# Five unread products on the tensor engine before one probability turn in each of seven groups

**Profiler page.** The page is one execution under the profiler, slowest core; times in us unless marked ns, Lnnn a source line. Parts: engine busy times, 40 slices in busy tenths (PEclk is TensorE's granted clock), DMA queues, the critical chain, the costliest instruction groups (busy, mean ns, idle before and its releaser), DMA issues.

```text
span 1081.5 us, 17178 instructions
## 1 busy us (share of the span) xinstructions
PE 871.0 (81%) x4656; PEld 582.2 (54%) x4656; DVE 767.0 (71%) x2687; ACT 556.5 (51%) x1744; POOL 408.7 (38%) x503
## 2 busy tenths in 40 slices
PE   6451299999469798888889888888888887987877
PEld 6331188888345455555555555555555555554555
DVE  3625367665457578779868878977986887876785
ACT  2622066656212266555556555655655655565761
POOL 3377643333431402613533253261344323233132
PEclk9965599999869999999999999999999999999997
DMA  9699758666220101111111120111002010110200
GB/s 260 238 354 363 265 209 290 246 237 226 80 47 1 32 10 21 41 25 19 23 37 19 24 48 13 22 34 35 18 14 47 13 28 13 21 23 8 40 9 11
DMA packets 140355, 93.66 MB, mean 87 GB/s; under 512 B 79866, under 2 KB 120292, under 8 KB 136292
## 3 DMA queue, kind: packets, MB, share of 16 engines
q1 hardware_dynamic: 135108, 82.06, 25.6%
q0 software_dynamic: 4096, 8.40, 2.6%
q10 hardware_dynamic: 1056, 2.10, 0.7%
HBM read 59.46 MB, written 33.06 MB: 86 GB/s over the span
## 4 chain that ended last, share of the span: by engine, by line
PE 41%; DVE 26%; POOL 12%; issue 10%; ACT 10%; DMA 2%; SPq 0%; DVEq 0%; ACTq 0%; POOLq 0%
POOL xs_dram L588 6%; PE U L1216 5%; ACT pr L834 5%; PE U L1220 5%; PE U L1217 5%; PE Y L1382 4%; PE M L1429 3%; DVE M L1151 3%; DVE xin L1049 3%; DVE h L1091 2%; DVE h_amax L1012 1%; DVE nmax L1151 1%; PE M L1424 1%; DVE h L1095 1%; DMA nat<-in_ctx 1%
## 5 line engine op out<-in xcount | busy, mean ns | idle before, releaser
L834 ACT ACTIVATE pr<-M,nmax 128x128 f32<-128x128 f32 x512 | 180.8, 368 | 75.6 <-DVE nmax L1151 66.6
L1151 DVE CUSTOM_DVE_ANT_0 M<-M,mneg 128x128 f32<-128x128 f32 x512 | 132.3, 319 | 17.8 <-PE M L1424 17.1
L1382 PE MATMUL Y<-h,w_f 128*128 128x512 f32 x256 | 139.6, 632 | 0.0
L839 ACT ACTIVATE pT<-M 128x512 f32<-128x512 f32 x121 | 72.6, 600 | 129.0 <-PE M L1429 128.9
L1216 PE MATMUL U<-xn_hi,w_hi 128*128 128x512 f32 x256 | 119.9, 468 | 4.0 <-DVE h L1095 2.1
L1091 DVE SCALAR_TENSOR_TENSOR h<-h,U 128x512 f32<-128x512 f32 x128 | 87.4, 683 | 35.2 <-ACT h L805 34.0
L1429 PE MATMUL M<-ident,pr 128*128 128x128 f32 x484 | 78.2, 285 | 35.9 <-ACT pr L834 24.0
L834 ACT ACTIVATION_READ_ACCUMULATOR pr<-M,nmax 128x1 f32 x512 | 105.9, 207 | 0.0
L805 ACT ACTIVATE h<-U 128x512 f32<-128x512 f32 x128 | 76.4, 597 | 56.2 <-PE U L1220 48.1
L1217 PE MATMUL U<-xn_hi,w_lo 128*128 128x512 f32 x256 | 103.3, 404 | 0.0
L1220 PE MATMUL U<-xn_lo,w_hi 128*128 128x512 f32 x256 | 103.1, 403 | 0.0
(11 more groups left out here) (373 smaller groups left out, 2027.1 us busy)
## 6 DMA issues: line engine op xcount, KB each, us to landing
wt<-w_dram SPq DMA_DIRECT2D x23, 1024.0 KB, 4.8
w_dram<-wt SPq DMA_DIRECT2D x8, 1024.0 KB, 8.7
xs_dram<-xr SPq DMA_DIRECT2D x1, 5888.0 KB, 20.8
ys_dram<-acc SPq DMA_DIRECT2D x12, 256.0 KB, 2.3
key_stack<-k_dram SPq DMA_DIRECT2D x192, 16.0 KB
wt<-k_dram SPq DMA_DIRECT2D x192, 16.0 KB
ys_dram<-part SPq DMA_DIRECT2D x11, 256.0 KB, 2.1
pr<-in_L_xattn_W SPq DMA_DIRECT2D x8, 256.0 KB, 6.4
```

What stands on the lines that cost most here:

```text
L834: done = nc.scalar.activation(pr[i % 2][:, c], bank[:, c], ACT.Exp, bias=nmax[i % 4][:, r:r + 1], scale=-1.0, accum_out=rsum[b % 2][:, HB ...
L839: nc.scalar.activation(pT[i % 2][:, :], bank[:, :], ACT.Copy).then_inc(emptied, 1)
L1151: ins = nc.vector.tensor_tensor_reduce(bank[:, c], bank[:, c], mneg[i // HB % 2][:, :], 1.0, BIG, ALU.add, ALU.min, nmax[i % 4][:, r:r + 1])
L1382: nc.tensor.matmul(Y[:, :], w2_f[:, e, cs], h32[i % 3][:, :], start=(c == 0), stop=(c == FC - 1)).then_inc(down_done, 1)
```

**Starting point.**

| what | value |
|---|---|
| median of 3 runs (lowest to highest) | 1086.97 us (1085.61 to 1089.36) |
| the profiled execution's own time | 1083.24 us |
| its span | 1081.5 us |
| PE busy | 871.0 us, 81% |
| DVE busy | 767.0 us, 71% |
| ACT busy | 556.5 us, 51% |
| mean granted TensorE clock | 0.935 |
| share of the chain of waits: PE, DVE, ACT | 41%, 26%, 10% |

**Computes.**

```python
x = x + tanh(g_xattn[0]) * moe_top2_of_8(layernorm(x), routed_by=ctx)
x = x + tanh(g_ffn[0])   * moe_top2_of_4(layernorm(x))      # h = silu(x@w1) * (x@w3); y = h@w2; gated sum
x = x + tanh(g_xattn[1]) * attention(layernorm(x), ctx, ctx, mask)  # 16 heads of 8
x = x + tanh(g_ffn[1])   * quantised_mlp(layernorm(x))      # blockwise fp4 quantising, 352 wide
...
scores = q @ k.T / sqrt(8);  p = softmax(scores);  attn = p @ v
```

**Patch.** Once a "back" of groups 0 to 6 has been issued, a flag is set. The first "pt" that comes after it issues five 128x512 products (fp32r, an identity times a weight tile) into the bank that this pt is about to fill, behind the wait for the bank and ahead of the wait for the probabilities. pt then overwrites them. Nothing reads them, and no other engine has a changed instruction.

```diff
 PLACED = {("gather", 1): -28.5}
+WARM = 5
...
+            boundary = False
             for what, i in pe_order:
                 step = (what, i)
                 if step in m_at:
                     bank, emptied, earlier = m_bank(step)
                     if earlier > 0:
                         pe.wait_ge(emptied, earlier)
+                if what == "back" and i < NG - 1:
+                    boundary = True
+                if what == "pt" and boundary:
+                    boundary = False
+                    for _ in range(WARM):
+                        nc.tensor.matmul(bank[:, :], ident_r[:, :], w1_hi[:, 0, :], start=True, stop=True)
                 if what in TAIL_EACH and i >= LAST_ROW * HB:
                     keep_clock(TAIL_EACH[what])
```

**After the run.** The edit saved 0.66% of the run time.

The changed kernel took 1079.06 us (median of 4 runs, 1078.36 to 1081.03), the kernel before 1086.29 us (median of 4, 1084.32 to 1089.36). The ratio is 0.9934, with a 95% interval of 0.9906 to 0.9961: faster by 0.7%, 7.2 us.

What follows compares the result with a forecast made beforehand. TensorE was taken as the limit except in the 1.69 us wait for ScalarE behind each back. 6.1 us saved less 0.7 gives -5.4, with 0.4 taken off; from 1086.97 that is 1082.0 us, range 1079.0 to 1087.0.

Steps and rivals of the forecast that it cites:

- A fall costs 1.4 to 1.6 us, four groups have one: about 6 us: Groups 2, 4, 5, 6, behind back: clock falls lengthen each group by 1.4 to 1.6 us; 6.1 us saved if all held.
- The products cost nothing in groups 1 to 6, since they fit into 1.69 us of idle time: Gap behind back, groups 1 to 6: five products take 1.15 us of 1.69 us idle, so the turn starts no later.
- 0.7 us more in group 0: Ahead of group 0's first turn: only 0.45 us idle, so the products add some 0.7 us, part on the path.
- The loss looks marginal, so 1.15 us more work should hold most of the four: Gaps behind back: groups 1 and 3 kept the clock, so 1.15 us more work should hold most of four falls.
- 0.4 us off for a fall that moves elsewhere, such as into the tail: Whole kernel: 0.4 us taken off the saving for a fall that stays or moves elsewhere, such as the tail.
- The opposite outcome, 1091 us, if the clock fell during the unread products: Seven gaps: products at 0.43 us each overrun by 0.5 us; about +4 us with group 0; slower by over 0.3%: 0.05.

**Why the prediction was right.**

Forecast: 1082.0 us, within 1079.0 to 1087.0, faster by more than 0.3%. Measured: 1079.06 us, 0.7% faster. The direction and the mechanism were right; that the time lies within the range, by 0.06 us, is luck (one of the four runs, 1078.36 us, is below it).

The main cause: TensorE's clock no longer falls from 2.4 to 1.2 GHz behind the waits around the turn of the summed mixture. In the 6 us that begin with the following probability turn, the kernel before was granted 0.72 to 0.77 of the clock in four of six groups, the changed kernel 1.00 in all six. With the five products in groups 0 to 3 alone, groups 1 to 3 had 1.00 and groups 4 to 6 had 0.72. With them in group 0 alone, five of six fell and the time was 1088.65 us, no better than before (1088.08); with them in groups 1 to 6 alone none fell, and it was 1078.54 us.

- *A fall costs 1.4 to 1.6 us, four groups have one: about 6 us.* Right for most groups. From one turn of the mixture to the next, groups 1 to 5 take 90.3 to 90.8 us without a fall and 91.7 to 92.3 with one behind the turn, over all traces; but group 6 lost only 1.2 (88.87 against 87.69). The part from group 0 to group 7 became shorter by 4.94 us in the traces. The sum does not hold for every kernel, though: with the five products in groups 0 to 3 alone, the time was 1085.74 us against 1085.66 before, although the clock was held behind three turns. Its trace had three more falls, at about 966, 987 and 998 us, and group 6 took 91.66 us there; why is open.
- *The products cost nothing in groups 1 to 6, since they fit into 1.69 us of idle time.* Right: they took 1.32 us, 0.44 stayed idle, and the probability turn started 2.46 us behind the turn of the mixture, against 2.54.
- *0.7 us more in group 0.* About right: the first probability turn went from 382.72 to 383.88 us, 1.16 later. Of this, 0.58 was there at the turn of the mixture already (361.48 to 362.06), ahead of the first added product, so 0.58 is left. Without the products of group 0 the kernel took 1078.54 us against 1079.06, in overlapping runs.
- *The loss looks marginal, so 1.15 us more work should hold most of the four.* They held all of them. Two products, 0.63 us, did as well (1078.16 us, full clock in all six groups); one was mostly too little: 1084.07 us, three of ten runs near 1078 and the rest above 1082, four falls behind the turns in the profiled one.
- *0.4 us off for a fall that moves elsewhere, such as into the tail.* This happened in the profiled execution, and was larger: 18 unread products in the tail, which both kernels have, took 6.32 us in place of 4.38, and the tail 2.1 us more. Whether the change brings it is open. From the turn of the last mixture to the end it was 95.8 us with the change and 95.7 with the five products in groups 1 to 6 alone, against 93.6 before, 93.6 with two products, 93.9 with one or with five ahead of the turn of the mixture, and 94.9 and 95.0 with the products in groups 0 to 3 and in group 0 alone. So it differs by up to 2.2 us between kernels whose tails are the same program. The other three timed runs of the changed kernel were 2.0 to 2.7 us shorter than the profiled one.
- *The opposite outcome, 1091 us, if the clock fell during the unread products.* It did not; the five took 1.32 us in each of groups 1 to 6 and 1.33 in group 0.

What was too small is the saving: 7.2 us between the medians, not 5.0 (the other 0.7 us of the miss is the median before, 1086.29 and not 1086.97). The forecast took the number of falls from one trace of the kernel before, which at 1083.24 us ran faster than each of the four timed runs beside the change (1084.32 to 1089.36), and subtracted them from the median. That typical runs of the kernel before have more falls than its trace is likely, but argued. The other profiled kernel with bare gaps (products in group 0 alone) had five falls behind the turns of the mixture, and further ones at about 972, 993 and 1003 us, in 1091.99 us. And of 19 later runs of the kernel before, the five slowest (1088.7 to 1092.9 us) were granted 0.931 to 0.934 of the clock on average, the five fastest (1082.3 to 1084.5 us) 0.937 to 0.943. The link is loose: the trace at 1083.24 us had 0.935.

**What to carry to other kernels.**

Look for stretches in which the same products take longer than elsewhere in the trace (here 630 ns in place of 390), and at the idle time of the engine just ahead of them; where TensorE is the limit right behind such a gap, unread products that fit into the idle time can buy back the clock at no cost, as here in groups 1 to 6. Try few: two 128x512 products did what five did, one mostly did not, and five also worked ahead of the gap. Runs of one kernel with such gaps differ by more than the gain (1082.28 to 1092.86 us for the kernel before), so look at more than one trace before sizing it.

**What the runs showed that was not expected.**

- The length of the gap alone does not tell whether the clock falls. Bare gaps of 1.69 us went with a fall in 12 of 15 cases over the profiled executions (before: 4 of 6; products in group 0 alone: 5 of 6; in groups 0 to 3: 3 of 3), but in group 1 never (2 of 2 kept the clock). Two products left 1.13 us of it idle, five products ahead of the turn of the mixture 1.29, and neither kernel had a fall there. Yet one wait for a transfer in the changed kernel was longer and did no harm; TensorE's timeline and the clock around it:

```profile
961.72 0.42 PE L1449 MATMUL OA<-pT,vst 128*32 128x128 f32 x8 [2.24 <-DMA vst<-v_dram]
```

```profile
956.00:960.00 4.00, 3.48 (x15) 2.12 (x15) 3.58 (x17) 3.05 (x13) 0.94 (x2) 1.00 0.20 39
960.00:964.00 4.00, 2.28 (x17) 1.48 (x18) 3.12 (x10) 1.06 (x7) 0.62 (x1) 1.00 0.56 46
```

  With the products in groups 0 to 3 alone, a wait of 2.17 us at the same step was followed by a fall (0.67 of the clock from 964 to 968 us); with two products in each group, one of 2.31 us was not (1.00 from 956 to 972 us). What tells them apart is open.
- Idle time need not be long for the clock to fall. In the kernel with one product it also fell at about 513 us, in a stretch of group 1 where TensorE had been idle for only 0.74 us (ahead of 510.26) and then made eight products of 128x128, two of 128x512 and twelve of 128x4 without a pause. That group took 91.40 us.
- The Trainium skill, "TensorE: Matmul & The Clock Gate", section "Why this matters for your kernels", advises against idle gaps of TensorE in the middle of a kernel, and puts the harmful length well above 1.7 us. Here falls went with gaps of 1.69 us, with another 0.76 us idle about 1 us ahead of them, so as a safe limit the figure did not hold.
- The same page, section "What's actually happening", says that the clock gate has two levels, 1.2 and 2.4 GHz, and none between. The trace agrees: neighbouring products start either 0.43 us (537.16 to 537.58 to 538.01) or 0.23 us apart; 0.72 for a window is a mean over both.
- Delaying back, the turn of the mixture, by 0.4 us was nearly free: with the five products ahead of it, the time from the turn of the mixture in group 1 to that in group 6 was 452.76 us (445.69 to 898.45), against 451.96 us (443.90 to 895.86) with them behind it. The medians were 1080.17 and 1079.06 us.
